# Pooled sums inside the last FFN tiles, candidates between half projections, one search pass fewer, and an earlier P in the attention tail

### What does this kernel compute?

```python
# x: (2, 1024, 256): 2048 tokens of width 256; two samples
x = x + tanh(g_xattn) * cross_attention(layernorm(x), ctx)   # 16 heads, 77 keys and a null key
x = x + tanh(g_ffn) * ffn(layernorm(x))

# ffn: ITER_SIZE = 1024 units are active at first, FULL_SIZE = 3072
def step(carry, _):
    xc, active, history, done = carry
    h = relu(einsum('btc,fc->btf', xc, Wm) * active[:, None, :])
    x_new = einsum('btf,cf->btc', h, Wp)
    pooled = x_new.mean(axis=1)
    ck = einsum('bd,fd->bf', relu(einsum('bc,dc->bd', pooled, Wc1)), Wc2)
    new_mask = _topk_mask(ck, ITER_SIZE)                 # the 1024 largest of 3072
    combined = clip(history + new_mask, 0.0, 1.0)
    novelty = (combined - history).sum(axis=1).mean() / ITER_SIZE
    done_next = logical_or(done, novelty < 0.7)
    ...                                                  # three steps; a done step changes nothing
```

### What does the change do?

- Step 8: the normalised FFN input `ffn_in(0)`, which ScalarE wrote at the end of step 7, comes behind `probs_high(7, 2)`; the squares of the last query tile and the split of the turned FFN input come ahead of the row norms.
- Tail (t = 16): the first two parts of P, high on ScalarE and low on VectorE, come ahead of the row norms of that step; the third stays behind them.
- Search: the pooled sums are made by 16 matmuls of four columns (one for each FFN group) on the unreduced sums `hs`, a pair behind each of the last hidden tiles and the last two pairs between the halves of projection 8; VectorE reduces the result out of PSUM instead of reducing the input. The candidates stand between the halves of projection 9.
- The second counting pass, which was over all 3072 candidates and followed by a third one for the final count, is dropped: the final count is taken at 128 thresholds at once, and the one that is met is picked out.
- The last tile is scaled, added and waited for in two halves.

```diff
--- before.py
+++ after.py
@@ -210,6 +210,9 @@
         BH = (0, 1, 5, 6)
         BC = (3, 4)
         BCF = ((5, 6), (5, 6), (3, 4), (3, 4))
+
+        def cuts(t):
+            return [slice(0, P), slice(P, D)] if t == TILES - 1 else [slice(0, D)]
 
         def y_bank(t):
             return t % 2 if t < 6 else t - 4 if t < 8 else (2, 7)[t % 2]
@@ -254,10 +257,10 @@
         krk = cols("krk", B * HEADS)[0:KEYS]
         krt = cols("krt", B * HEADS)[0:KEYS]
         hs = cols("hs", FT * CH).rearrange("p (j c) -> p j c", j=FT)
-        hb = cols("hb", FT * B).rearrange("p (j b) -> p j b", j=FT)
         plT = cols("plT", DK * B).rearrange("p (k b) -> p k b", k=DK)
         srch = cols("srch", 16)
         cmax = cols("cmax", 3)
+        onec = cols("onec", 1)
         assert used[0] <= SMALL, used[0]
 
         g_at = [o_xn]
@@ -516,8 +519,8 @@
                 sp.dma_start(ot[c], yo[:, c % 2, :, :]).then_inc(y_out[c], 16)
 
             c = CH - 1
-            for k0, k1, done in ((0, CT - 1, y_out[c]), (CT - 1, CT, y_last)):
-                sp.wait_ge(y_added, CT * c + k1 - 9)
+            for k0, k1, n, done in ((0, CT - 1, 6, y_out[c]), (CT - 1, CT, 8, y_last)):
+                sp.wait_ge(y_added, n)
                 sp.dma_start(ot[c][:, k0:k1, :], yo[:, c % 2, k0:k1, :]).then_inc(done, 16)
             sp.wait_ge(y_last, 16)
             for c in range(CH):
@@ -609,9 +612,10 @@
             for t in range(TILES, TILES + 2):
                 add_attention(t - 2)
             for t in range(9, TILES):
-                pool.wait_ge(y_scaled, t - 8)
-                pool.tensor_tensor(yo[:, t // CT % 2, t % CT, :], yo[:, t // CT % 2, t % CT, :], resid[:, t, :],
-                                   ALU.add).then_inc(y_added, 1)
+                for n, cut in enumerate(cuts(t)):
+                    pool.wait_ge(y_scaled, t - 8 + n)
+                    pool.tensor_tensor(yo[:, t // CT % 2, t % CT, cut], yo[:, t // CT % 2, t % CT, cut],
+                                       resid[:, t, cut], ALU.add).then_inc(y_added, 1)
 
             pool.wait_ge(flag_ready, 1)
             go = pool.value_load(flag[0:1, 0:1])
@@ -854,7 +858,12 @@
                 probs_high(t - 1, 2)
                 if n is not None:
                     hidden_high(n + 1)
+                if t == 8:
+                    ffn_in(0)
                 attention_out(t - 1)
+                if t == 8:
+                    squares(TPB - 1 + t)
+                    xc_high(0)
                 if t == 7:
                     wm_high(0)
                     wm_high(1)
@@ -864,12 +873,10 @@
                     row_norms(t)
                 if t in NORMS:
                     query_norms(NORMS[t])
-                if t <= TPB:
+                if t < TPB:
                     if t + 1 in TURN:
                         norm_x(TURN[t + 1])
                     squares(TPB - 1 + t)
-                if t == 8:
-                    xc_high(0)
                 if n is not None:
                     hidden_high(n + 2)
                     hidden_high(n + 3)
@@ -877,8 +884,6 @@
                     norm_out(t - 2)
                 if t == 9:
                     wp_high(1)
-                if t == 7:
-                    ffn_in(0)
                 if t == 11:
                     ffn_in(1)
                 if t == 12:
@@ -888,10 +893,11 @@
                 if t == 15:
                     xc_high(2)
             t = TILES
+            for g in range(2):
+                probs_high(t - 1, g)
             row_norms(t)
+            probs_high(t - 1, 2)
             norm_out(t - 2)
-            for g in range(3):
-                probs_high(t - 1, g)
             attention_out(t - 1)
             row_norms(t + 1)
             norm_out(t - 1)
@@ -920,8 +926,9 @@
                 if t == 12:
                     act.wait_ge(y_out[1], 16)
                 act.wait_ge(pe_y, t + 1)
-                act.activation(yo[:, t // CT % 2, t % CT, :], ps[:, y_bank(t), 0:D], ACT.Copy,
-                               scale=tg[:, 1:2]).then_inc(y_scaled, 1)
+                for cut in cuts(t):
+                    act.activation(yo[:, t // CT % 2, t % CT, cut], ps[:, y_bank(t), cut], ACT.Copy,
+                                   scale=tg[:, 1:2]).then_inc(y_scaled, 1)
 
             act.wait_ge(flag_ready, 1)
             go = act.value_load(flag[0:1, 0:1])
@@ -1161,6 +1168,15 @@
                 dve.wait_ge(pe_y, t + 1)
                 dve.scalar_tensor_tensor(yo[:, f % 2, k, :], ps[:, y_bank(t), 0:D], tg[:, 1:2],
                                          resid[:, t, :], ALU.mult, ALU.add).then_inc(y_ready, 1)
+
+            def partition_ids():
+                pid, thr = srch[:, 3:4], srch[:, 4:5]
+                dve.memset(onec, 1.0).then_inc(filled, 1)
+                dve.wait_ge(g_iota, 1)
+                do(dve.tensor_copy(pid, part_i[:, :]))
+                do(dve.tensor_scalar(thr, pid, SPREAD - 0.5, -float(SPREAD), ALU.is_gt, ALU.mult))
+                do(dve.tensor_tensor(srch[:, 10:11], pid, thr, ALU.add))
+                do(dve.tensor_scalar(pid, srch[:, 10:11], 1.0, None, ALU.add))
 
             first_norm()
             context()
@@ -1230,33 +1246,36 @@
                     stats(t, 1)
                     stats(t, 2)
                     variances(t)
+                if t == TPB:
+                    sum_squares(TPB - 1 + t)
+                    dve.wait_ge(ss_ready, TILES)
+                    xc_low(0)
                 if t in NORMS:
                     sums_max(NORMS[t])
                 if t >= 2:
                     inverse_roots(t)
                 if t in NORMS:
                     query_norms(NORMS[t])
-                if t <= TPB:
+                if t < TPB:
                     sum_squares(TPB - 1 + t)
                 if n is not None:
                     hidden_low(n + 2)
                     hidden_low(n + 3)
                 if y is not None:
                     add_ffn(y + 1)
-                if t == 8:
-                    dve.wait_ge(ss_ready, TILES)
-                    xc_low(0)
                 if t == 12:
                     xc_low(1)
                 if t == 15:
                     xc_low(2)
+            partition_ids()
             t = TILES
+            for g in range(2):
+                probs_low(t - 1, g)
             stats(t, 1)
             stats(t, 2)
             variances(t)
             inverse_roots(t)
-            for g in range(3):
-                probs_low(t - 1, g)
+            probs_low(t - 1, 2)
             add_ffn(6)
             t += 1
             stats(t, 1)
@@ -1279,47 +1298,41 @@
             for j in range(FT):
                 hidden_low(3 * FT + j)
 
-            dve.tensor_reduce(hb[:, :, :], hs[:, :, :].rearrange("p j (b c) -> p j b c", b=B), AX.X,
+            bm, lo, w, pid, thr, cnt, ind, c_old, c_new, met = (srch[:, n:n + 1] for n in range(10))
+            pid_0, need = srch[:, 10:11], srch[:, 11:12]
+            add_ffn(8)
+            dve.wait_ge(search_pe, 1)
+            dve.tensor_reduce(plT[:, :, :], ps[:, BC[0]:BC[0] + DK, 0:CH].rearrange("p k (b c) -> p k b c", b=B), AX.X,
                               ALU.add).then_inc(search_dve, 1)
-            add_ffn(8)
-            bm, lo, w, pid, thr, cnt, ind, c_old, c_new, short = (srch[:, n:n + 1] for n in range(10))
-            dve.wait_ge(search_pe, 1)
-            dve.tensor_scalar(plT[:, :, :].rearrange("p k b -> p (k b)"), ps[:, BC[0], 0:DK * B], 1.0 / N, None,
-                              ALU.mult).then_inc(search_dve, 1)
             dve.wait_ge(search_pe, 2)
             for b in range(B):
                 dve.tensor_scalar(rT[:, HD * b:HD * b + HD], ps[0:HID, BC[1], b:b + 1].to_broadcast([HID, HD]),
-                                  0.0, None, ALU.max).then_inc(search_dve, 1)
-
-            dve.wait_ge(g_iota, 1)
-            do(dve.tensor_copy(pid, part_i[:, :]))
-            do(dve.tensor_scalar(thr, pid, SPREAD - 0.5, -float(SPREAD), ALU.is_gt, ALU.mult))
-            do(dve.scalar_tensor_tensor(pid, pid, 1.0, thr, ALU.add, ALU.add))
+                                  1.0 / N, 0.0, ALU.mult, ALU.max).then_inc(search_dve, 1)
+
             for n in range(3):
                 dve.wait_ge(ck_copied, n + 1)
                 (put if n < 2 else do)(dve.tensor_reduce(cmax[:, n:n + 1], ck[:, ITER * n:ITER * n + ITER], AX.X, ALU.max,
-                                      apply_absolute_value=True))
+                                                         apply_absolute_value=True))
             do(dve.tensor_reduce(bm, cmax, AX.X, ALU.max))
             put(dve.tensor_scalar(lo, bm, -1.01, -1e-30, ALU.mult, ALU.add))
             do(dve.tensor_scalar(w, bm, 2.02 / SPREAD, 2e-30 / SPREAD, ALU.mult, ALU.add))
-            for n in range(2):
-                do(dve.tensor_scalar(thr, pid, w, lo, ALU.mult, ALU.add))
-                do(dve.tensor_scalar(over[:, :], ck[:, :], thr, None, ALU.is_gt, ALU.add, accum_out=cnt))
```

(111 more changed lines are left out.)

### What does the profiler show before the change?

The page is one execution under the profiler, slowest core; times in us unless marked ns, Lnnn a source line. Parts: engine busy times, 40 slices in busy tenths (PEclk is TensorE's granted clock), DMA queues, the critical chain, the costliest instruction groups (busy, mean ns, idle before and its releaser), DMA issues.

```text
span 367.6 us, 5281 instructions
## 1 busy us (share of the span) xinstructions
PE 333.5 (91%) x2022; PEld 296.3 (81%) x2022; DVE 234.3 (64%) x515; ACT 163.8 (45%) x329; POOL 104.2 (28%) x98
## 2 busy tenths in 40 slices
PE   0499839999999999999799999999999799999993
PEld 0268728888899999999789899999999787873993
DVE  2858764445776879886887875667765446522545
ACT  3566734434445454455466444344473246402110
POOL 8220012001414535343425624223424220000121
PEclk9999978999999999999899999999999899985998
DMA  5980000005000000000000000000000070000011
GB/s 196 382 276 0 3 0 2 0 10 220 0 0 2 1 2 3 0 0 3 0 3 0 2 0 2 0 0 2 2 1 3 0 196 5 0 2 0 0 59 60
DMA packets 9651, 13.17 MB, mean 36 GB/s; under 512 B 955, under 2 KB 8537, under 8 KB 9561
## 3 DMA queue, kind: packets, MB, share of 16 engines
q1 hardware_dynamic: 9265, 12.81, 10.5%
q10 hardware_dynamic: 296, 0.01, 0.0%
q0 software_dynamic: 64, 0.01, 0.0%
HBM read 10.72 MB, written 2.10 MB: 35 GB/s over the span
## 4 chain that ended last, share of the span: by engine, by line
PE 81%; DVE 10%; ACT 4%; DMA 2%; issue 1%; POOL 1%; SPq 0%; ACTq 0%; DVEq 0%; POOLq 0%
PE ps L1335 21%; PE ps L1337 20%; PE ps L1336 20%; PE ps L1525 5%; PE ps L1475 4%; PE ps L1681 3%; PE ps L1408 2%; DMA resid<-in_x_dram 2%; PE ps L1453 1%; PE ps L1422 1%; DVE small L986 1%; DVE small L1014 1%; PE ps L1671 1%; PE ps L1540 1%; DVE xf L1009 1%
## 5 line engine op out<-in xcount | busy, mean ns | idle before, releaser
L564 POOL TENSOR_TENSOR E<-E,small 128x1248 f32<-128x1248 f32 x16 | 36.4, 2277 | 56.9 <-DVE small L1051 56.9
L1335 PE MATMUL ps<-VWh,ph 128*128 128x256 f32 x160 | 48.0, 300 | 4.8 <-DVE pl L1089 4.6
L768 ACT ACTIVATE ph<-ps 128x512 fp32r<-128x512 f32 (+1 forms) x48 | 23.5, 524 | 52.3 <-PE ps L1525 52.3
L1337 PE MATMUL ps<-VWh,pl 128*128 128x256 f32 x160 | 46.5, 291 | 0.0
L1336 PE MATMUL ps<-VWl,ph 128*128 128x256 f32 x160 | 46.4, 290 | 0.0
L1335 PEld LDWEIGHTS ps<-VWh,ph 128*128 128x128 f32 x160 | 31.8, 199 | 7.2 <-issue 6.2
L1089 DVE TENSOR_TENSOR pl<-ps,ph 128x512 fp32r<-128x512 f32 (+1 forms) x48 | 27.1, 593 | 15.7 <-ACT ph L768 15.7
L1335 PE MATMUL ps<-Ah,xnh 128*128 128x390 f32 (+1 forms) x96 | 33.9, 354 | 0.0
L1336 PE MATMUL ps<-Al,xnh 128*128 128x390 f32 (+1 forms) x96 | 33.8, 352 | 0.0
L1337 PE MATMUL ps<-Ah,xnl 128*128 128x390 f32 (+1 forms) x96 | 33.8, 352 | 0.0
L1335 PE MATMUL ps<-Wqh,xnh 128*128 128x512 f32 x64 | 27.5, 430 | 6.5 <-DVE xf L1009 6.4
(11 more groups left out here) (189 smaller groups left out, 831.2 us busy)
## 6 DMA issues: line engine op xcount, KB each, us to landing
resid<-in_x_dram SPq DMA_DIRECT2D x4, 512.0 KB, 7.9
Wkv_s<-in_L_xattn_Wkv_dram SPq DMA_DIRECT2D x2, 1024.0 KB, 8.7
out_dram<-yo SPq DMA_DIRECT2D x3, 512.0 KB, 4.9
wq_raw<-in_L_xattn_Wq_dram SPq DMA_DIRECT2D x1, 1024.0 KB, 8.7
wqT<-in_L_xattn_WqT_dram SPq DMA_DIRECT2D x1, 1024.0 KB, 13.9
Wo_s<-in_L_xattn_Wo_dram SPq DMA_DIRECT2D x1, 1024.0 KB, 15.7
wp_raw<-in_L_ffn_Wp_dram SPq DMA_DIRECT2D x1, 1024.0 KB, 5.7
wm_raw<-in_L_ffn_Wm_dram SPq DMA_DIRECT2D x1, 1024.0 KB, 7.8
```

The source lines that it names most:

```text
L564: pool.tensor_tensor(E[:, t % 2, 0:PACK].rearrange("p (h j) -> p h j", h=HEADS), E[:, t % 2, 0:PACK].rearrange("p (h j) -> p h j", h=HEADS ...
L768: act.activation(ph[:, k0:k1, :], ps[:, BT[n % 2], 0:P * (k1 - k0)].rearrange("p (m t) -> p m t", t=P), ACT.Copy).then_inc(p_hi, 1)
L1335: pe.matmul(dst, lh, rh, start=first, stop=False)
L1337: return pe.matmul(dst, ll, rh, start=False, stop=last)
```

### How fast was the old version?

| | before |
|---|---|
| median of three runs | 371.39 us |
| the profiled execution | 369.44 us, span 367.6 us |
| mean granted clock of TensorE | 0.96 |
| PE busy | 333.5 us, 91% of the span |
| DVE, ACT, POOL busy | 234.3, 163.8, 104.2 us |
| chain that ended last | PE 81%, DVE 10%, ACT 4% |
| last projection matmul issued | 360.87 us |
| last tile, ACT scale then POOL add | 0.47 us, then 0.73 us |
| last work before the branch | DVE flag at 363.51 us |

### Did it help?

Change in run time: -3.5%.

The changed kernel takes 357.94 us (median of four, 357.29 to 358.40) against 371.32 us (370.87 to 371.43) of the kernel before in the same call, 13.4 us less. The recorded ratio is 0.9654, 95% interval 0.9634 to 0.9674; the quotient of the two medians is 0.9640, inside that interval. The profiled execution of the change took 358.00 us with a span of 356.2 us; that of the kernel before had 369.44 us and 367.6 us and was the shortest of its kind there by 1.4 us. The two traces can therefore account for 11.4 us of the 13.4.

What follows compares the result with a forecast made beforehand. TensorE was taken to bound the kernel where the change acts, except for short waits and half-clock stretches behind them. Gains of 3.6 + 0.2 + 4.6 + 0.3 = 8.7 us gave 362.7 us, range 359.2 to 367.0.

Steps and rivals of the forecast that it cites:

- The tail: Last attention product: 2.47 us wait and 1.5 us of half clock go, FFN input 0.4 us late; net 3.6 us.
- The candidates and projection 9: Search: candidates behind half a projection, and the start of projection 9, should gain clock; 4.6 us taken.
- a fall midway: Search: the clock falls within the candidates; about 4 us gained, a new 1 us wait included.
- half clock from the start: Search: the candidates run at half clock from their start; about 0.5 us gained, a new 1 us wait included.
- The full-clock case: Search: full clock throughout the candidates and the start of projection 9; about 6.5 us gained, new 1 us wait included.
- a new wait of 1 us: Search: TensorE waits 1 us for VectorE's addition of tile 8 ahead of the reduction; included in the search cases.
- The end: End of kernel: dropped pass takes VectorE's search off the end, halved last tile ends 0.3 us earlier; 0.3 us.
- Step 8: Wait of 2.11 us in step 8: VectorE scales scores until 176.07, low part follows whatever ScalarE does; 0.2 us gained.

### Why was the prediction wrong: the end of the kernel was sized at a fraction, and the search too small?

The main cause of the measured outcome is TensorE's clock in the search: 5.64 of the 11.40 us between the two traces lie there, 3.54 us in the tail and 2.46 us at the end. Before the change a block of 3.63 us of two-column matmuls, the pooled sums, stood ahead of the candidates; the clock fell to 0.50 behind it and stayed there for 13.6 us, through all the candidates and the first matmuls of projection 9. With the sums spread over the last hidden tiles the clock stays at 1.00 and the candidates take 5.41 us instead of 10.61. With the block and the old place of the candidates put back the kernel took 365.40 us against 357.94, 7.5 us more; with the candidates' place alone put back it took 358.66 us and kept its clock. With the block alone put back three executions took 365.06 to 367.16 us and one 358.35 us; in the trace of the first of them the clock fell 1.1 us behind the block. So it is the weaving of the sums that keeps the clock, and the half projection ahead of the candidates hides only a short wait. Why a block of such matmuls loses the clock in most executions and not in all stays open.

The prediction was 362.7 us, range 359.2 to 367.0; 357.94 us lies below the range. Point by point:

- **The tail, 3.6 us forecast: right.** It said that the wait of 2.47 us for the low part of P goes, that a half-clock stretch worth 1.5 us goes with it, and that the last FFN input comes 0.4 us late. The stretch of the trace got 3.54 us shorter: the wait of 2.47 us went, a new one of 0.62 us came, and TensorE's busy time in it fell by 1.68 us (21.39 to 19.71), which is the half clock. With the norms put ahead of P again the kernel took 362.53 us, 4.6 us more. Of that, 0.76 us is five small operations of VectorE for the search, its partition numbers, which the change moved ahead of these norms.
- **The candidates and projection 9, 4.6 us forecast: right in mechanism, too small.** It weighed a full clock (6.5 us) against a fall midway (4) and half clock from the start (0.5), because the candidates fill only 64 rows. None of the five traces in which they began at full clock shows a fall within them. From the turn of the last FFN input to the end of the last projection the gain is 5.64 us. The full-clock case, which had a new wait of 1 us already taken off, was itself 0.9 us too high. From the first layer on the gain is 6.34 us (33.34 to 27.00); up to it 0.70 us were lost (21.48 to 22.18), since the wait ahead of the first layer grew from 0.26 to 0.73 us and TensorE was busy for 0.22 us more.
- **The end, 0.3 us forecast: the step that failed.** It said that the dropped pass takes VectorE's search off the end, gave that no number, and put its whole 0.3 us on the halved last tile. The traces show the other way round: the shorter search was worth 2.46 us and the halves nothing. Before, the flag came at 363.65 us, 2.5 us behind the last projection (361.15), and 3.95 us passed between the flag and the end of the span; now it is done at 349.58, ahead of the last projection, and the span ends 3.99 us behind that projection instead of 6.45. That is 2.46 us. With the old passes put back, and the halves kept, the kernel took 360.39 us, 2.45 us more. In the traces the halved tile brought nothing (no kernel was run with it alone set back): from the start of ScalarE's scaling to the end of GpSimd's addition it took 1.28 us whole (361.18 to 362.46) and 1.30 us in halves (352.25 to 353.55).
- **Step 8, 0.2 us forecast: about right for the order (0.3 to 0.6 us), and missed for the clock in this trace.** It read that VectorE, busy with the scores until 176.07 us, decides when that wait ends, whatever ScalarE does. That holds but for the last 0.23 us, in which VectorE stood idle until ScalarE's high part was there (it began the low part at 176.29). The wait of TensorE went from 2.11 to 1.78 us. Unforeseen was that the clock did not fall behind it in the trace of the change, 1.5 us up to the next turn, of which 0.6 us was lost again later. This is luck and no result of the order: of six traces with the new order and the same wait the clock fell in four. It was also paid for, as this execution had come to step 8 1.7 us late, from a start that the change does not touch. The kernel with the old order took 358.32 us, no safe difference from 357.94.
- **What a sum on one trace can't hold.** The profiled execution before the change took 369.44 us, and the median beside the result was 371.32. Beside the later runs it took 370.3 to 370.5 us. The sum of 8.7 us was taken from the measured median; the trace pair shows 11.4 us, and the remaining 2.0 us of the 13.4 is the distance between that execution and the median. Why it was the shorter one is not shown.

Why the time lies below the range is in part known. The 11.4 us of the trace pair, taken from 371.4, give 360.0 us, which is still inside; the 2.0 us between the execution before and its median take it below 359.2, and these no run explains. Against that stood a range whose end was too small: with the forecast's own full-clock case in the search the sum gives 360.8 us, and with 2.46 us in place of 0.3 for the end 358.6 us.

The Trainium skill, page "TensorE: Matmul & The Clock Gate", section "What's actually happening", says that the number of matmuls at the low clock varies from run to run with the phase of the gate at the kernel's start. The traces show such a variation from run to run too, in whether the clock falls in the middle of the kernel; the phase itself no trace shows. Behind the same wait of 1.8 us in the same order the clock stayed at 1.00 in two kernels and fell in four, in one of them to 0.68 and 0.75 in the two stretches of 3 us from 177 us on, and of four executions of the kernel with the pooled sums in one block three took 365.1 to 367.2 us and one 358.35.

### What carries over to other kernels?

Spread matmuls of a few columns among dense ones: the work costs TensorE about the same time (the stretch up to the first layer took 22.18 us with the sums woven in and 21.48 us with a block of them), but the block lost the clock for what followed. Its removal, with the new place of the candidates, gained 5.64 us in the trace; putting both back cost 7.5 us, as the clock then fell some 4 us earlier than it had before the change. Price the end of the kernel as a race of its own: find what ends last (here a flag, not the stores), take the distance from there to the end of the span, and ask which chain takes over once that one is short. When a wait is read from a trace, see which engine's last instruction ends it; moving ScalarE's work away from it was worth 3.5 us in the tail, where ScalarE was late, and 0.3 to 0.6 us in step 8, where VectorE was. And before a gain of a stretch is put down to the change, look at the same stretch in the traces of the other kernels that share its code: here a late start and a clock that did not fall stood in one trace as -1.69 and +1.84 us.

### What did the runs show of the hardware that was not expected?

- The same 12 matmuls of 64 rows and 512 columns neither raised the clock nor lost it in any trace: begun at 0.50 they stayed there for 10.6 us with TensorE busy all the time (three traces), begun at 1.00 they stayed there for their 5.41 us (five traces, the change and the kernel with the candidates ahead of all of projection 9 among them).
- A busy TensorE lost its clock. In the kernel with all pooled sums in one block and the candidates straight behind the first layer, the block of four-column matmuls kept TensorE busy without a gap for 4.12 us, and the clock fell inside it; the window from 322 to 324 us, with 2.00 of 2.00 us busy, has 0.91:

```profile
322.00:324.00 2.00, 2.00 (x19) 2.00 (x18) 0.00 (x0) 0.00 (x0) 0.00 (x0) 0.91 0.00 0
324.00:326.00 2.00, 1.36 (x8) 1.18 (x8) 0.51 (x3) 0.00 (x0) 0.00 (x0) 0.50 0.00 0
```
